# A raw tensor laid out by sample, channel and tile, and a last stage that reads 32 KB pieces with one DMA per unit

## The chip, the cores and the metric

The kernel runs on one core of a Trainium2 chip. The metric is the device time of one execution, in microseconds; less is better.

## The reference

The input has 8 samples of 32 channels of 512 x 512 float32. For every sample a small attention (mean over the image, a linear layer, softmax over 4) mixes four 3 x 3 kernels into one, and the sample is convolved with it. Then comes a batch norm over all samples and a ReLU:

```python
pooled = x.mean(axis=(2, 3))
att = jax.nn.softmax(pooled @ w_att.T + b_att, axis=1)
k_comb = jnp.einsum('bk,koiuv->boiuv', att, kernels)
out = jax.vmap(conv_one)(x, k_comb)          # 3 x 3, stride 1, SAME
mean = out.mean(axis=(0, 2, 3)); var = out.var(axis=(0, 2, 3))
scale = (gamma * lax.rsqrt(var + EPS))[None, :, None, None]
out = (out - mean[None, :, None, None]) * scale + beta[None, :, None, None]
return jnp.maximum(out, 0.0)
```

The batch norm needs the mean and the variance of the whole convolution before one output value can be written. The convolution's result, 268 MB, doesn't fit on the core, so it goes out to DRAM and is read back.

## The kernel before

**First stage.** An image is cut into 32 tiles (TILES) of 16 rows. TensorE computes a tile into four banks of PSUM with 128 partitions, a partition being one output channel and one of four quarters of the tile's values. ScalarE copies two halves of a tile into `raw_tile` (L413) and writes it to DRAM with one DMA (`write_raw`, L422): 128 partitions of 2048 floats, 8 KB each. VectorE makes the statistics. Loads of the input are issued from SyncE (SP), the raw writes from ScalarE. SP's DMAs run on queue q1, ScalarE's on q10; both queues use the same 16 DMA engines. A raw buffer is used again two tiles later, after its write has landed (`raw_written`).

**Last stage.** It works in 64 units (8 samples by UNITS = 8) of four output channels (QUAD) over a whole image. A unit is 4 channels x 32 tiles on the 128 partitions, partition 4t + c, and 8192 floats (32 KB) on each: the four quarters of that tile, 2048 floats each. So a unit is 4 MB. SP reads it into one of four slots (`read_tile`: two halves of `ahead`, and the buffers `head` and `rest`, which the first stage no longer needs). A slot is read again as soon as ScalarE has normalised the unit in it (`ring`, the wait on `normalised`). ScalarE normalises a unit in two halves, upper and lower eight rows of every tile, each by two activations (L499) that read a slot and write into the arena, and issues the writes of a half (`write`, L483). There is one output buffer per half; it is used again for the next unit after its writes have landed (`out_written`). The output buffer of half 0 lies over `raw_tile`, so the very first normalising also waits for all raw writes.

**The names the change touches.** `raws` are the two DRAM tensors that hold the convolution's result, with a row of PITCH floats. `read` (L299) issues four DMAs for a unit, one for each channel: 32 partitions (every fourth one), on each four quarters of 8 KB from four different rows of `raws`. `write` issues four DMAs for a half, one per channel: 32 partitions of 16 KB. Every DMA raises its semaphore by 16, so the waits count 16 x QUAD per unit or half.

Of the kernel before, what the change touches and what calls it, by code (L numbers as in the profile page):

```python
# [8 lines left out]
F32 = mybir.dt.float32  # L9
F32R = mybir.dt.float32r  # L10

P = 128
# [3 lines left out]
def dynamic_conv_batchnorm_relu(  # L16
# [25 lines left out]

    B, CI, H, W = x.shape
    K, CO, _, KS, _ = kernels.shape
    assert (CI, CO, KS) == (32, 32, 3) and K * CO == P
    TAPS = KS + 1
    X = W // 2
    WIN = 8
    TILES = H // (2 * WIN)
    LOADED = WIN // 2 + 1  # L50
    PAIRS = 2
    G = P // CI
# [6 lines left out]
    RING_IN = 4  # L59
    QUAD = 4  # L60
    UNITS = CO // QUAD
    STRETCH = WIN * X
    UNIT = QUAD * FLAT
    HALVES = 2
# [3 lines left out]
    with ExitStack() as ctx:  # L68
# [3 lines left out]
        def sem(name):  # L72
            return ctx.enter_context(nc.semaphore(name))
# [1 line left out]

        PITCH = TILES * WIN * X + 1024
        raws = [nc.dram_tensor(f"raw_conv{i}", [B // 2, P, PITCH], F32, kind="Internal").ap() for i in range(2)]

# [3 lines left out]
        flat_tile = arena[:, :, :].rearrange("p (s k) x -> p s (k x)", s=RING_OUT)  # L86
# [13 lines left out]
        def as_unit(tensor):  # L100
            flat = tensor[:, :, :, :].rearrange("p s w c -> p (s w c)").bitcast(F32)
            return flat[:, 0:UNIT]

        read_tile = [ahead[:, i, :] for i in range(2)] + [as_unit(head), as_unit(rest)]
# [38 lines left out]
        read_loaded = [sem(f"read_loaded{i}") for i in range(RING_IN)]  # L143
        out_written = [sem(f"out_written{i}") for i in range(RING_OUT)]
# [76 lines left out]
        def _(sp):  # L221
# [70 lines left out]


            def read(b, u, slot, i):
                src = raws[i][bass.ds(b - i * B // 2, 1), bass.ds(QUAD * G * u, QUAD * G), 0:TILES * STRETCH]
                src = src.rearrange("b (c q) (t x) -> (b c) t q x", c=QUAD, x=STRETCH)
                for c in range(QUAD):
                    dst = read_tile[slot][c:P:QUAD, :].rearrange("p (q x) -> p q x", q=G)
                    sp.dma_start(dst, src[c, :, :, :]).then_inc(read_loaded[slot], 16)  # L299

            for s in range(2):
                sp.wait_ge(raw_written[s], 16 * TILES // 2)
            for s in range(RING_IN):
                if s == 1:
                    sp.wait_ge(w_sum_chain, W_SUM_STEPS * B)
                if s == 2:
                    sp.wait_ge(pair_done, PAIRS * B * TILES)
                read(0, s, s, 0)
# [3 lines left out]
            def ring(b, v, next_b, next_v, i):  # L312


                for s in range(RING_IN):
                    u = UNITS * b + RING_IN * v + s

                    sp.wait_ge(normalised, 2 * HALVES * u + 2 * HALVES)
                    read(next_b, RING_IN * next_v + s, s, i)

            for i in range(2):
# [3 lines left out]
                b = (i + 1) * B // 2 - 1  # L325
# [1 line left out]
                if i == 0:  # L327
                    ring(b, 1, b + 1, 0, 1)
            for s in range(RING_OUT):
                sp.wait_ge(out_written[s], 16 * QUAD * B * UNITS)  # L330

        @block.gpsimd
        def _(pool):
# [35 lines left out]
        def _(act):  # L369
# [47 lines left out]
            def write_raw(b, t, slot, i):  # L417

                act.wait_ge(raw_copied, PAIRS * (TILES * b + t) + PAIRS)
                dst = raws[i][bass.ds(b - i * B // 2, 1), :, bass.ds(WIN * X * t, WIN * X)]  # L420
                dst = dst.rearrange("b p x -> (b p) x")
                act.dma_start(dst, raw_tile[:, slot, :, :].rearrange("p w x -> p (w x)")).then_inc(raw_written[slot], 16)  # L422


# [10 lines left out]
            def step(b, t, slot, i):  # L435
                n = TILES * b + t
                other = 1 - slot
                if not (fixed(t) and t == 0):
                    copy_pair(n - 1, 1, other)
                    write_raw(b, t - 1, other, i)  # L440
                last = fixed(n) and n == B * TILES - 1
                if not last:

                    if fixed(t) and t == TILES - 1:
                        split_head(b + 1, 0, other)
                    else:
                        split_head(b, t + 1, other)
                    copy_head(n + 1, other)
                pool_next(b, t, slot)
                if not fixed(n) or n >= 2:  # L450

                    act.wait_ge(raw_written[slot], 8 * (n - slot))
                    act.wait_ge(stats_done, PAIRS * n - 2)
                copy_pair(n, 0, slot)
                if fixed(t) and t == TILES - 1:
                    if not (fixed(b) and b == B - 1):
                        split_w_head(b + 1)
                    copy_pair(n, 1, slot)
                    write_raw(b, t, slot, i)
# [18 lines left out]
            def write(b, u, half):  # L478
                act.wait_ge(normalised, 2 * HALVES * (UNITS * b + u) + 2 * half + 2)
                dst = out[bass.ds(b, 1), bass.ds(QUAD * u, QUAD), :, :]  # L480
                dst = dst.rearrange("b c (t h r) x -> h (b c) t (r x)", t=TILES, h=HALVES)
                for c in range(QUAD):
                    act.dma_start(dst[half, c, :, :], flat_tile[c:P:QUAD, half, :]).then_inc(out_written[half], 16)  # L483

            def normalise(b, v, first=False):
                for s in range(RING_IN):

                    act.wait_ge(read_loaded[s], 16 * QUAD * (UNITS // RING_IN * b + v) + 16 * QUAD)
                    c = bass.ds(RING_IN * v + s, 1)
                    source = read_tile[s].rearrange("p (r f h w x) -> p h f r w x", r=2, f=2, h=HALVES, x=X)  # L490
                    for half in range(HALVES):
                        if not first or s > 0:

                            act.wait_ge(out_written[half], 16 * QUAD * (UNITS * b + RING_IN * v + s))
                        elif half == 0:
                            for i in range(2):
                                act.wait_ge(raw_written[i], 16 * B * TILES // 2)
                        for f in range(2):
                            nc.scalar.activation(norm_tile[:, half, f, :, :, :], source[:, half, f, :, :, :], ACT.Relu,  # L499
                                                 bias=unit_shift[:, c], scale=unit_scale[:, c]).then_inc(normalised, 1)  # L500
                        write(b, RING_IN * v + s, half)

            normalise(0, 0, first=True)
            normalise(0, 1)
            with act.Fori(1, B) as b:
                normalise(b, 0)
                normalise(b, 1)
# [284 lines left out]
```

## Time and profile before

| | |
|---|---|
| time, median of 3 runs | 4231.63 us (4230.94 to 4231.88) |
| profiled execution, its own time | 4230.76 us |
| its span, first to last instruction | 4228.9 us |
| PE busy | 2874.5 us (68% of the span) |
| ScalarE busy | 2719.1 us (64%) |
| VectorE busy | 2386.3 us (56%) |
| HBM read, written | 838.06 MB, 536.87 MB |
| packets on q1, q10 | 262992, 61440 |

The profile is one execution. Busy shares of engines are means over two stages that differ in everything; the rows below are therefore taken by stretches, in microseconds from the start of the span. A packet is one piece that a DMA engine moves, or a signal of a few bytes behind a DMA.

### The profile page before, as it was taken

The page shows a single profiled execution, that of the slowest core. Times are in us where ns is not written, and L with a number is a line of the kernel's source. Part 1 is how long each engine was busy: PE and PEld are TensorE (multiplying, and loading weights), DVE is VectorE, ACT ScalarE, POOL GpSimd, SP SyncE. Part 2 cuts the span into 40 slices and gives each one's busy share as a digit, 9 for nine tenths or more (in the row PEclk, how much of TensorE's full clock was granted, in tenths as well). Part 3 has the DMA queues.
Part 4 walks back from the last instruction along what each step waited for, and adds up shares of the span by engine and source line. Part 5 has one row for each costly group of instructions (what it writes and reads, how often), then busy time and mean ns, then how long its engine had stood idle before and what let it go on. Part 6 is the DMA issues. An engine that isn't in the chain of part 4 may idle for free.

```text
span 4228.9 us, 46249 instructions
## 1 busy us (share of the span) xinstructions
PE 2874.5 (68%) x12320; PEld 2316.0 (55%) x12320; DVE 2386.3 (56%) x2232; ACT 2719.1 (64%) x1826; POOL 4.5 (0%) x14
## 2 busy tenths in 40 slices
PE   0999999999999999999999999999100000000000
PEld 0888888888888888888888888888000000000000
DVE  1787878888887888888788888878100000000000
ACT  8777777777777777777777776555444444444444
POOL 0000000000000000000000000000000000000000
PEclk9999999999999999999999999999555555555555
DMA  9988888898898888889888887666999999999998
GB/s 373 298 290 296 290 294 293 276 309 290 280 305 294 293 290 296 290 280 306 295 293 291 294 291 237 200 201 236 405 428 429 428 428 428 427 428 429 428 429 355
DMA packets 324470, 1376.61 MB, mean 326 GB/s; under 512 B 62032, under 2 KB 62288, under 8 KB 209744
## 3 DMA queue, kind: packets, MB, share of 16 engines
q1 hardware_dynamic: 262992, 839.31, 57.6%
q10 hardware_dynamic: 61440, 536.92, 31.7%
q14 instruction: 29, 0.24, 0.0%
q8 instruction: 9, 0.15, 0.0%
HBM read 838.06 MB, written 536.87 MB: 325 GB/s over the span
## 4 chain that ended last, share of the span: by engine, by line
PE 68%; DMA 14%; ACT 4%; issue 4%; ACTq 3%; another core or an unknown queue 3%; SPq 2%; DVE 0%; DVEq 0%
PE ps L751 68%; DMA out_dram<-arena 6%; DMA rest<-raw_conv 5%; ACT arena L499 4%; ACTq L483 3%; SPq L299 2%; DMA ahead<-raw_conv 2%; DMA arena<-in_x_dram 2%; DVE sample_mv L622 0%; DVE rest L589 0%; DVE w_sum L573 0%; ACT arena L371 0%; SPq L226 0%; PE ps L721 0%
## 5 line engine op out<-in xcount | busy, mean ns | idle before, releaser
L751 PE MATMUL ps<-head,w_head 128*128 128x512 f32 x4096 | 1121.4, 395 | 10.4 <-DVE head L596 10.1
L751 PE MATMUL ps<-rest,w_head 128*128 128x512 f32 x4096 | 1120.6, 395 | 0.0
L751 PE MATMUL ps<-head,w_rest 128*128 128x512 f32 x4096 | 1120.5, 395 | 0.0
L589 DVE TENSOR_TENSOR rest<-x_tile,head 128x2560 fp32r<-128x2560 f32 x256 | 723.5, 2826 | 459.0 <-ACT head L388 457.8
L413 ACT ACTIVATE arena<-ps 128x1024 f32<-128x1024 f32 x512 | 520.2, 1016 | 571.3 <-PE ps L751 571.3
L751 PEld LDWEIGHTS ps<-head,w_head 128*128 128x128 f32 x4096 | 770.2, 188 | 196.0 <-issue 13.2
L751 PEld LDWEIGHTS ps<-head,w_rest 128*128 128x128 f32 x4096 | 770.6, 188 | 184.3 <-DVE w_rest L582 0.2
L751 PEld LDWEIGHTS ps<-rest,w_head 128*128 128x128 f32 x4096 | 769.0, 188 | 187.0 <-DVE rest L603 4.2
L388 ACT ACTIVATE head<-x_tile 128x2560 fp32r<-128x2560 f32 x256 | 644.3, 2517 | 177.8 <-ACT arena L413 173.5
L608 DVE BATCH_NORM_STATS2 stats<-arena 128x512 f32 (+1 forms) x1024 | 633.0, 681 | 14.4 <-ACT arena L413 6.6
L407 ACT ACTIVATE head<-head 64x2072 fp32r<-64x2072 f32 x256 | 496.6, 1940 | 8.1
L499 ACT ACTIVATE arena<-ahead,unit_shift,unit_scale 128x2048 f32<-128x2048 f32 x128 | 276.0, 2206 | 348.7 <-DMA ahead<-raw_conv 209.0
L371 ACT ACTIVATE arena<-arena 128x2048 f32<-128x2048 f32 x256 | 490.4, 1916 | 9.0 <-DMA arena<-in_x_dram 3.8
L599 DVE CAST rest<-rest 64x2072 fp32r<-64x2072 f32 x256 | 316.2, 1235 | 8.1
L603 DVE CAST rest<-rest 64x2072 fp32r<-64x2072 f32 x256 | 315.8, 1234 | 8.1
L596 DVE CAST head<-head 64x2072 fp32r<-64x2072 f32 x256 | 315.8, 1234 | 8.0
L499 ACT ACTIVATE arena<-rest,unit_shift,unit_scale 128x2048 f32<-128x2048 f32 x64 | 138.0, 2206 | 186.6 <-DMA rest<-raw_conv 130.7
L499 ACT ACTIVATE arena<-head,unit_shift,unit_scale 128x2048 f32<-128x2048 f32 x64 | 138.0, 2206 | 153.8 <-DMA out_dram<-arena 129.6
L721 PE MATMUL ps<-sums,ones 128*128 128x32 f32 x16 | 2.8, 256 | 81.9 <-ACT arena L371 81.9
L543 DVE TENSOR_SCALAR pooled<-ps 128x32 f32<-128x32 f32 x8 | 1.5, 192 | 84.6 <-PE ps L721 84.6
L721 PEld LDWEIGHTS ps<-sums,ones 128*128 128x128 f32 x16 | 3.1, 204 | 82.8 <-ACT arena L371 82.2
L371 ACT ACTIVATION_READ_ACCUMULATOR arena<-arena (+1 forms) x256 | 47.0, 183 | 0.0
(66 smaller groups left out, 116.9 us busy)
## 6 DMA issues: line engine op xcount, KB each, us to landing
arena<-in_x_dram SPq DMA_DIRECT2D x256, 1024.0 KB, 7.6
raw_conv<-arena ACTq DMA_DIRECT2D x256, 1024.0 KB, 5.9
out_dram<-arena ACTq DMA_DIRECT2D x512, 512.0 KB, 9.0
x_tile<-in_x_dram SPq DMA_DIRECT2D x2040, 128.0 KB, 2.6
ahead<-raw_conv SPq DMA_DIRECT2D x128, 1024.0 KB, 43.2
head<-raw_conv SPq DMA_DIRECT2D x64, 1024.0 KB, 43.9
rest<-raw_conv SPq DMA_DIRECT2D x64, 1024.0 KB, 44.1
x_tile<-in_x_dram SPq DMA_DIRECT2D x512, 64.0 KB, 2.7
```

The source lines that it names most:

```text
L371: nc.scalar.activation(arena[:, slot, :], arena[:, slot, :], ACT.Copy, accum_out=sums[:, bass.ds(c, 1)]).then_inc(pool_summed, 1)
L388: nc.scalar.activation(split_view(head, slot), x_view(slot), ACT.Copy).then_inc(head_ready, 1)
L407: nc.scalar.activation(to, of, ACT.Copy).then_inc(odd_head_low_ready, 1)
L413: nc.scalar.activation(raw_tile[:, slot, 4 * half:4 * half + 4, :].rearrange("p w c -> p (w c)"), ps[:, bank:bank + 2, :].rearrange("p a n ...
L483: act.dma_start(dst[half, c, :, :], flat_tile[c:P:QUAD, half, :]).then_inc(out_written[half], 16)
L499: nc.scalar.activation(norm_tile[:, half, f, :, :, :], source[:, half, f, :, :, :], ACT.Relu, bias=unit_shift[:, c], scale=unit_scale[:, c ...
L589: nc.vector.tensor_tensor(split_view(rest, slot), x_view(slot), split_view(head, slot).bitcast(F32), ALU.subtract).then_inc(rest_ready, 1)
L596: nc.vector.tensor_copy(to, of).then_inc(odd_head_up_ready, 1)
L599: nc.vector.tensor_copy(to, of).then_inc(odd_rest_ready, 1)
L603: nc.vector.tensor_copy(to, of).then_inc(odd_rest_ready, 1)
L608: last = nc.vector.bn_stats(stats[:, bass.ds(4 * t + 2 * half + a, 1), :].rearrange("p o s -> p (o s)"), raw_tile[:, slot, 4 * half + 2 * ...
L751: last = nc.tensor.matmul(ps[:, 4 * slot + bank, :], w[:, s, :], part[:, slot, 2 * bank:2 * bank + 2, at:at + X], start=(i == 0 and s == 0 ...
```

## The change

The raw tensor's rows are now output channels instead of partitions. In a row, each tile has a block of 32 KB and 1 KB of padding (BLOCK = UNIT + 256 floats), and the four quarters of the tile stand in it side by side. The raw writes go there: 128 partitions as 32 channels by 4 quarters, each 8 KB as before, the four of a channel adjoining. A unit's read takes one piece of 32 KB for each of the 128 partitions, in one DMA of 4 MB instead of four of 1 MB. A half's output goes out in one DMA of 2 MB instead of four of 512 KB, still in pieces of 16 KB. The waits count accordingly. Nothing is computed otherwise.

```diff
@@ -75,8 +75,9 @@
 
 
 
-        PITCH = TILES * WIN * X + 1024
-        raws = [nc.dram_tensor(f"raw_conv{i}", [B // 2, P, PITCH], F32, kind="Internal").ap() for i in range(2)]
+        BLOCK = UNIT + 256
+        PITCH = TILES * BLOCK + 1024
+        raws = [nc.dram_tensor(f"raw_conv{i}", [B // 2, CO, PITCH], F32, kind="Internal").ap() for i in range(2)]
 
 
 
@@ -292,11 +293,9 @@
 
 
             def read(b, u, slot, i):
-                src = raws[i][bass.ds(b - i * B // 2, 1), bass.ds(QUAD * G * u, QUAD * G), 0:TILES * STRETCH]
-                src = src.rearrange("b (c q) (t x) -> (b c) t q x", c=QUAD, x=STRETCH)
-                for c in range(QUAD):
-                    dst = read_tile[slot][c:P:QUAD, :].rearrange("p (q x) -> p q x", q=G)
-                    sp.dma_start(dst, src[c, :, :, :]).then_inc(read_loaded[slot], 16)
+                src = raws[i][bass.ds(b - i * B // 2, 1), bass.ds(QUAD * u, QUAD), 0:TILES * BLOCK]
+                src = src.rearrange("b c (t x) -> t (b c) x", x=BLOCK)[:, :, 0:UNIT]
+                sp.dma_start(read_tile[slot], src).then_inc(read_loaded[slot], 16)
 
             for s in range(2):
                 sp.wait_ge(raw_written[s], 16 * TILES // 2)
@@ -327,7 +326,7 @@
                 if i == 0:
                     ring(b, 1, b + 1, 0, 1)
             for s in range(RING_OUT):
-                sp.wait_ge(out_written[s], 16 * QUAD * B * UNITS)
+                sp.wait_ge(out_written[s], 16 * B * UNITS)
 
         @block.gpsimd
         def _(pool):
@@ -417,8 +416,8 @@
             def write_raw(b, t, slot, i):
 
                 act.wait_ge(raw_copied, PAIRS * (TILES * b + t) + PAIRS)
-                dst = raws[i][bass.ds(b - i * B // 2, 1), :, bass.ds(WIN * X * t, WIN * X)]
-                dst = dst.rearrange("b p x -> (b p) x")
+                dst = raws[i][bass.ds(b - i * B // 2, 1), :, bass.ds(BLOCK * t, UNIT)]
+                dst = dst.rearrange("b o (q x) -> (b o) q x", q=G)
                 act.dma_start(dst, raw_tile[:, slot, :, :].rearrange("p w x -> p (w x)")).then_inc(raw_written[slot], 16)
 
 
@@ -478,20 +477,19 @@
             def write(b, u, half):
                 act.wait_ge(normalised, 2 * HALVES * (UNITS * b + u) + 2 * half + 2)
                 dst = out[bass.ds(b, 1), bass.ds(QUAD * u, QUAD), :, :]
-                dst = dst.rearrange("b c (t h r) x -> h (b c) t (r x)", t=TILES, h=HALVES)
-                for c in range(QUAD):
-                    act.dma_start(dst[half, c, :, :], flat_tile[c:P:QUAD, half, :]).then_inc(out_written[half], 16)
+                dst = dst.rearrange("b c (t h r) x -> h t (b c) (r x)", t=TILES, h=HALVES)
+                act.dma_start(dst[half, :, :, :], flat_tile[:, half, :]).then_inc(out_written[half], 16)
 
             def normalise(b, v, first=False):
                 for s in range(RING_IN):
 
-                    act.wait_ge(read_loaded[s], 16 * QUAD * (UNITS // RING_IN * b + v) + 16 * QUAD)
+                    act.wait_ge(read_loaded[s], 16 * (UNITS // RING_IN * b + v) + 16)
                     c = bass.ds(RING_IN * v + s, 1)
                     source = read_tile[s].rearrange("p (r f h w x) -> p h f r w x", r=2, f=2, h=HALVES, x=X)
                     for half in range(HALVES):
                         if not first or s > 0:
 
-                            act.wait_ge(out_written[half], 16 * QUAD * (UNITS * b + RING_IN * v + s))
+                            act.wait_ge(out_written[half], 16 * (UNITS * b + RING_IN * v + s))
                         elif half == 0:
                             for i in range(2):
                                 act.wait_ge(raw_written[i], 16 * B * TILES // 2)
```

On SP's queue, at the end of the first stage and the start of the ring, this stood before (`ahead`, `head` and `rest` are the slots; the semaphores that a row waits for are in brackets):

```order
L299 DMA ahead<-raw_conv 32x4x2048 [waits raw_written1,raw_written0]
L299 DMA ahead<-raw_conv 32x4x2048 x3
L299 DMA ahead<-raw_conv 32x4x2048 [waits w_sum_chain]
L299 DMA ahead<-raw_conv 32x4x2048 x3
L299 DMA head<-raw_conv 32x4x2048 [waits pair_done]
L299 DMA head<-raw_conv 32x4x2048 x3
L299 DMA rest<-raw_conv 32x4x2048 x4
```

And this stands there now, together with the first reads of the ring:

```order
L298 DMA ahead<-raw_conv 128x1x8192 [waits raw_written1,raw_written0]
L298 DMA ahead<-raw_conv 128x1x8192 [waits w_sum_chain]
L298 DMA head<-raw_conv 128x1x8192 [waits pair_done]
L298 DMA rest<-raw_conv 128x1x8192
L321 UNCONDITIONAL_BRANCH [waits raw_written1,raw_written0]
L321 ISA
L298 ISA [waits normalised]
L298 DMA ahead<-raw_conv 128x1x8192
```

The waits stand where they stood; each slot has one row where it had four.

On ScalarE's queue, from the last raw write into the last stage, before:

```order
L422 DMA raw_conv<-arena 128x2048 [waits raw_copied]
L475 ACT_TABLE_LOAD
L475 ACTIVATE by_channel<-by_channel 128x32 [waits varsum_ready]
L499 ACTIVATE arena<-ahead,unit_shift,unit_scale 128x2x4x256 [waits raw_written0,raw_written1,read_loaded0,scale_ready]
L499 ACTIVATE arena<-ahead,unit_shift,unit_scale 128x2x4x256
L483 DMA out_dram<-arena 32x4096 [waits normalised]
L483 DMA out_dram<-arena 32x4096 x3
L499 ACTIVATE arena<-ahead,unit_shift,unit_scale 128x2x4x256 x2
L483 DMA out_dram<-arena 32x4096 [waits normalised]
L483 DMA out_dram<-arena 32x4096 x3
L499 ACTIVATE arena<-ahead,unit_shift,unit_scale 128x2x4x256 [waits out_written0,read_loaded1]
```

And now:

```order
L421 DMA raw_conv<-arena 32x4x2048 [waits raw_copied]
L474 ACT_TABLE_LOAD
L474 ACTIVATE by_channel<-by_channel 128x32 [waits varsum_ready]
L497 ACTIVATE arena<-ahead,unit_shift,unit_scale 128x2x4x256 [waits raw_written0,raw_written1,read_loaded0,scale_ready]
L497 ACTIVATE arena<-ahead,unit_shift,unit_scale 128x2x4x256
L481 DMA out_dram<-arena 32x4x4096 [waits normalised]
L497 ACTIVATE arena<-ahead,unit_shift,unit_scale 128x2x4x256 x2
L481 DMA out_dram<-arena 32x4x4096 [waits normalised]
L497 ACTIVATE arena<-ahead,unit_shift,unit_scale 128x2x4x256 [waits out_written0,read_loaded1]
```

Two activations and one DMA now make a half, where there were two and four; the waits before them are the same.

## Rows read from the trace of the kernel before

**Rows 1.** The page: the span, and its 40 equal slices for clock, DMA and GB/s

```profile
span 4228.9 us, 46249 instructions
...
PEclk9999999999999999999999999999555555555555
DMA  9988888898898888889888887666999999999998
GB/s 373 298 290 296 290 294 293 276 309 290 280 305 294 293 290 296 290 280 306 295 293 291 294 291 237 200 201 236 405 428 429 428 428 428 427 428 429 428 429 355
```

**Rows 2.** Busy time by stretches: engines' busy us and count, clock, DMA share, GB/s

```profile
1000.00:2900.00 1900.00, 1899.77 (x8152) 1530.62 (x8151) 1569.49 (x1442) 1375.48 (x979) 0.00 (x0) 1.00 0.83 277
...
3100.00:3300.00 200.00, 0.00 (x0) 0.00 (x0) 0.00 (x0) 86.25 (x40) 0.00 (x0) 0.50 1.01 429
...
3900.00:4100.00 200.00, 0.00 (x0) 0.00 (x0) 0.00 (x0) 86.69 (x41) 0.00 (x0) 0.50 1.01 428
...
4180.00:4229.00 49.00, 0.00 (x0) 0.00 (x0) 0.00 (x0) 20.22 (x10) 0.00 (x0) 0.50 0.64 272
```

**Rows 3.** ScalarE in order of time, from the last raw write: start us, us, what

```profile
2971.92 0.34 ACTq L422 DMA_DIRECT2D raw_conv<-arena  x1
...
2984.70 4.31 ACT L499 ACTIVATE arena<-ahead,unit_shift,unit_scale 128x2048 f32<-128x2048 f32 x2 [4.05 <-DVE unit_shift L698]
2989.05 2.51 ACTq L483 DMA_DIRECT2D out_dram<-arena  x4
...
3001.63 4.31 ACT L499 ACTIVATE arena<-ahead,unit_shift,unit_scale 128x2048 f32<-128x2048 f32 x2 [5.72 <-DMA out_dram<-arena]
3005.97 2.42 ACTq L483 DMA_DIRECT2D out_dram<-arena  x4
...
3018.57 4.31 ACT L499 ACTIVATE arena<-head,unit_shift,unit_scale 128x2048 f32<-128x2048 f32 x2 [4.63 <-DMA out_dram<-arena]
...
3047.97 2.45 ACTq L483 DMA_DIRECT2D out_dram<-arena  x4
```

**Rows 4.** DMA queues from 3100 to 4100: packets, MB, share of 16 engines

```profile
DMA packets 49063, 428.01 MB, mean 428 GB/s; under 512 B 9780, under 2 KB 9780, under 8 KB 9780
...
q1 hardware_dynamic: 29603, 215.62, 51.1%
q10 hardware_dynamic: 19456, 212.36, 49.9%
```

**Rows 5.** DMA queues from 3000 to 3100

```profile
q10 hardware_dynamic: 2265, 24.79, 58.2%
q1 hardware_dynamic: 2480, 18.02, 42.7%
```

**Rows 6.** Waits from 3100 to 4200: us in total, times, longest

```profile
ACT arena L499 <- DMA ahead<-raw_conv: 209.0, 24, 12.0
ACT arena L499 <- DMA out_dram<-arena: 190.1, 44, 5.8
ACT arena L499 <- DMA rest<-raw_conv: 122.2, 13, 11.8
```

**Rows 7.** The four output DMAs issued from 4214.2 to 4216.4, to their landing

```profile
DMA to landing us min/median/max: 2.9/3.8/4.5
```

**Rows 8.** The four output DMAs issued from 3006.0 to 3007.8

```profile
DMA to landing us min/median/max: 6.4/8.6/10.7
```

**Rows 9.** SP in order of time, the read issued at 3048.11

```profile
3048.11 2.96 SPq L299 DMA_DIRECT2D rest<-raw_conv  x4
```

**Rows 10.** The raw write issued at 2971.9

```profile
DMA to landing us min/median/max: 10.6/10.6/10.6
```

**Rows 11.** The page's DMA issues: KB each, median us to landing

```profile
raw_conv<-arena ACTq DMA_DIRECT2D x256, 1024.0 KB, 5.9
```

## The prediction

> **What bounds the kernel now.** I read the slices of the span first [rows 1]. They show two stages. In the first 28 slices TensorE's clock is at its upper level; a stretch of it has PE busy for 1899.77 of 1900 us while the DMA engines still have 17% to spare [rows 2]. In the last twelve PE does nothing and the DMA engines are full: share 1.01 and 428 or 429 GB/s in stretch after stretch, with ScalarE busy for 86 of 200 us [rows 2]. So the last stage is bound by what 16 DMA engines can move, and the change touches little else. It begins at 2984.70 [rows 3], ends with the span, and moves 64 units of 4.19 MB in and 4.19 MB out. At 428 GB/s a unit costs 8.389 / 0.428 = 19.6 us. Only the end of it is loose: from 4180 the share is 0.64 over 49 us, 17.6 us unused [rows 2].
>
> Next the queues. From 3100 to 4100 q1 (reads) had 215.62 MB, which is 26321 pieces of 8 KB, in 51.1% of 16 x 1000 us: 0.311 us a piece with its share of the signals. q10 (writes) had 212.36 MB, 12961 pieces of 16 KB, in 49.9%: 0.616 us [rows 4]. The rest of the packets are the signals that follow each DMA, one on each engine. Setting 0.010 us for a signal as my estimate (one to eight reads, one to two writes), the pieces are 0.3095 and 0.611 us. The second 8 KB costs 0.3015 us, so the fixed part is 0.008 us and a piece of 32 KB should take 0.3095 + 3 x 0.3015 = 1.214 us.
>
> Then who goes when both queues have work. From 3000 to 3100 q10 moved 24.79 MB and q1 18.02 MB. In bytes that is 1.38 to 1; in packets it is 2265 to 2480 [rows 5]. **So the engines alternate by pieces, not by bytes**, and the queue with the larger pieces gets the larger share. This decides the case.
>
> **The change, part by part.** *Fewer pieces.* Per unit and engine there are 32 reads of 0.3095, 16 writes of 0.611 and 12 signals: 19.80 us, against 19.6 elapsed, since the share reads 1.01. After: 8 x 1.214 + 16 x 0.611 + 3 signals = 19.52, and 19.33 if the same overlap of 1% holds; I take 19.4. No row has a piece of 32 KB, so the bounds are 19.3 (all fixed parts gone, overlap kept) and 19.6 (nothing won). The gain is 0.2 us a unit, 13 us in all.
>
> The Trainium skill (DMA: Bandwidth & Descriptors, Bandwidth) has 341 GB/s for 1 MB and 425 for 16 MB in one DMA, which would make the merging itself worth much. The trace already has 428 GB/s with 1 MB and 512 KB DMAs, because others are queued behind each. By the same page's ceiling of 435 GB/s a unit could not go below 19.3 us, an estimate from its figure that agrees with the lower bound above.
>
> *Fewer issues.* ScalarE's four issues of a half take 2.4 to 2.5 us in a row [rows 3], one about 0.6. This is idle time of an engine that is not the bound, and matters only where a write is waited for (below). SP's issues fall from 256 to 64 and are never waited for by themselves.
>
> *Turns.* Now a unit takes 36 turns of reads (32 pieces, 4 signals) and 24 of writes. Reads are what lags: in 3100 to 4200 ScalarE waits longest for a read unit (209.0 + 122.2 us against 190.1 for a write) [rows 6]. Four reads deep, their queue is never empty, so the engines never idle. Afterwards a unit takes 9 turns of reads and 18 of writes. A whole unit is read in the turns of one written half, so reads run ahead, fill all four slots, and each next read is asked for only when a slot comes free. What lags then is the writes, and only two can be open. Their loop is what I must price.
>
> *The loop of a half.* Normalising takes 4.31 us and the issue starts 0.04 later [rows 3]. With no reads about, the first DMA of a half lands 2.9 us after its issue [rows 7], of which its own two pieces are 1.22, so issue and landing cost about 1.65. The next normalising starts some 0.1 after the landing: the last of four is issued near 3007.8, lands at most 10.7 us later, and ScalarE starts at 3018.57 [rows 3, 8]. Fixed: 4.31 + 0.04 + 1.65 + 0.1 = 6.1 us. The eight pieces of the half add 4.9: 11.0 us alone. Each read piece that gets between adds 1.214. The slot's read is asked for at the same moment as the second half's write (SP issues at 3048.11, ScalarE at 3047.97 [rows 3, 9]), so with all 8 read pieces in between the loop is 11.0 + 9.7 = 20.7 us, above the 19.4 of work. One piece less gives 19.5, and the work bounds again.
>
> How many get in is open. With reads streaming, the first DMA of a half lands 6.4 us after its issue, not 2.9 [rows 7, 8]: 3.5 us, of which two or three turns are its own alternation, so about eight reads already stood committed ahead of it. Whether that is eight pieces or 64 KB I can't tell (9.7 or 2.4 us with the new pieces). It cuts both ways: a write issued 0.14 us before the read may have pieces committed ahead of it; one that meets a running read waits longer. I take the middle of 19.4 and 20.7, **20.1 us a unit**, the range of this term being 19.4 to 21.2 (half a microsecond for engines that don't run in step, since a half is done when the slowest is).
>
> *Start of the stage.* The last raw tile is written beside the reads of slots 2 and 3, at 2971.92, and lands 10.6 us later, 2982.5, before ScalarE needs its buffer at 2984.70 [rows 3, 10]. Beside 32 KB pieces its 8 pieces take 8 x (0.31 + 1.214) = 12.2, plus 1.65 and 2.4 of committed reads: 2988.2. The first normalising waits for it: +3.6 us (0 to 11, by the two readings of what is committed).
>
> *First stage.* The raw writes keep their 128 pieces of 8 KB, with another row pitch. Their landing is 5.9 us at the median [rows 11] and a buffer is wanted again two tiles later, far more; so 0. Without that cover each late write would hold up ScalarE's copy and then PE.
>
> **The sum.** Start 2988.3; two halves with one issue between, 4.35 + 0.6 + 4.31, release unit 0 at 2997.6. 59 more releases at 20.1: 4183.5. Unit 60: 4203.6. Units 61 to 63 have no reads beside them: 3 x 11.0, 4236.6. The last write: 0.04 + 1.65 + 4.9, and 0.4 to the end: 4243.6. So the idle 17.6 us of today's end shrink, and the loop takes back more. Against the span of 4228.9 that is +14.7; the profiled run lay 1.86 above its span and 0.87 below the median of 4231.63, so 4243.6 + 1.9 + 0.9 = **4246 us**, 0.35% slower. Break-even is 20.1 - 14.7 / 60 = 19.86 us a unit. A measurement of this kernel tells about 0.2% (8.5 us) from no change.
>
> **Rivals.**
> 1. *The engines stay full* (faster). Write pieces stand committed ahead of the read often enough, the loop stays under the work: 60 x 0.7 = 42 us less than the forecast, 4204. For it: the missing piece is a single one out of eight, and the committed work that [rows 7, 8] show. Against: only two writes deep, any lateness is lost. The Trainium skill (DMA: Bandwidth & Descriptors, Queues, rings and completion order) says that an engine drains a whole packet, typically 9 to 17 descriptors, before it switches rows; then a half's pieces would pass as one and this rival would be the outcome. The packet counts [rows 5] speak for turns of one piece, and I give that reading little. Chance 0.24.
> 2. *The loop is always fully mixed* (slower by more). 20.7 to 21.2 us a unit: 60 x 0.6 to 60 x 1.1 more than the forecast, 4282 to 4312. Chance 0.18.
> 3. *The pieces are cut* into 8 KB again on the way. Then reads keep 33 turns against 18, still lag, and the engines stay full as now: 12 signals become 3, 0.09 us a unit, 4226 to 4232. Chance 0.08.
> 4. *The new addresses are slower*, in the 33 KB steps of the raw tensor or in the one write over four channels 1 MB apart. Every 1% on the pieces is 12.4 us; 3% would give 4270 or more. Both kinds of address run at 428 GB/s now with other steps. Chance 0.05.
>
> The forecast itself, loop of 19.6 to 20.6, 4216 to 4276, has 0.45.
>
> **How the numbers follow.** Faster by over 0.2% (under 4223): rival 1, and the part of the forecast under 19.75, 0.28. Within 0.2%: rival 3 and loops of 19.75 to 20.0, 0.18. Slower: the rest, 0.54. The range leaves out the lowest tail of rival 1 and the upper part of rival 2: 4206 to 4288. The likeliest case alone has 4216 to 4276.
>
> **What would show it.** The forecast is right where the packets of the last stage fall from about 49,000 to 22,000 in a millisecond; ScalarE waits for writes almost alone, and hardly for reads; the DMA share in mid-stage falls to about 0.97; a read of 4 MB lands within 10 to 18 us of its issue; the stage starts 3 to 4 us late; the first stage is as it was. Wrong: a share of 1.01 and 430 GB/s up to the end (rival 1), waits for reads as now with 8 KB packets (rival 3), or pieces longer than 1.22 us (rival 4). The weak step is the number of read pieces inside the write loop: one piece is 1.2 us a unit, 73 us in all.

## The result: 3.5% slower

The changed kernel takes 4380.59 us (median of 4 runs, 4376.57 to 4383.10), the kernel before 4231.28 beside it: a ratio of 1.0354, 95% interval 1.0342 to 1.0366. The forecast had the right sign and a tenth of the size. The profiled execution has a span of 4374.7 us, 145.8 more than before.

The slices of the page answer to [rows 1]. The first 27 or so are as they were, up to the clock's fall. The last stage is longer and no longer at 428 GB/s:

```profile
span 4374.7 us, 44713 instructions
...
PEclk9999999999999999999999999996555555555555
DMA  9888988888898898888888876669999999999998
GB/s 366 294 294 285 299 291 295 289 295 292 277 309 292 272 311 295 289 292 294 294 278 305 293 256 202 202 215 402 396 374 375 368 373 367 385 378 370 377 377 367
```

By stretches (columns as in [rows 2]) the first stage has not moved: 1899.66 us of PE against 1899.77, the same 277 GB/s. In the last one the DMA share has fallen from 1.01 to between 0.91 and 0.94, for instance:

```profile
1000.00:2900.00 1900.00, 1899.66 (x8148) 1529.87 (x8147) 1568.69 (x1443) 1374.87 (x978) 0.00 (x0) 1.00 0.83 277
...
3300.00:3500.00 200.00, 0.00 (x0) 0.00 (x0) 0.00 (x0) 75.43 (x36) 0.00 (x0) 0.50 0.91 370
...
3700.00:3900.00 200.00, 0.00 (x0) 0.00 (x0) 0.00 (x0) 77.62 (x36) 0.00 (x0) 0.50 0.93 376
```

The queues from 3100 to 4100, beside [rows 4]. There are 19372 packets instead of 49063, so the pieces are as large as intended. q1's 188.22 MB are 5744 pieces of 32 KB in 48.0% of 16 x 1000 us, 1.337 us each. q10's 16 KB pieces still cost 0.616:

```profile
DMA packets 19372, 376.19 MB, mean 376 GB/s; under 512 B 2155, under 2 KB 2155, under 8 KB 2155
...
q1 hardware_dynamic: 6464, 188.22, 48.0%
q10 hardware_dynamic: 12907, 187.96, 44.2%
```

And the waits from 3100 to 4200, beside [rows 6]. ScalarE no longer waits for any read; it waits for its own writes, and for longer than for everything together before:

```profile
ACT arena L497 <- DMA out_dram<-arena: 682.2, 100, 13.4
```

One cycle of the last stage, ScalarE in order of time (start us, us, what, idle before and its releaser), and SP's row beside it:

```profile
3613.86 4.31 ACT L497 ACTIVATE arena<-ahead,unit_shift,unit_scale 128x2048 f32<-128x2048 f32 x2 [13.28 <-DMA out_dram<-arena]
3618.34 0.55 ACTq L481 DMA_DIRECT2D out_dram<-arena  x1
3619.01 4.31 ACT L497 ACTIVATE arena<-ahead,unit_shift,unit_scale 128x2048 f32<-128x2048 f32 x2 [0.84 <-DMA out_dram<-arena]
3623.49 0.55 ACTq L481 DMA_DIRECT2D out_dram<-arena  x1
3636.57 4.31 ACT L497 ACTIVATE arena<-ahead,unit_shift,unit_scale 128x2048 f32<-128x2048 f32 x2 [13.25 <-DMA out_dram<-arena]
3641.05 0.55 ACTq L481 DMA_DIRECT2D out_dram<-arena  x1
...
3618.20 23.25 SPq L298 DMA_DIRECT2D ahead<-raw_conv  x2
```

At 3618.17 the second half of a unit is normalised, and that one event asks for both the read of the freed slot (3618.20) and the write of the half (3618.34). The write, 2 MB, lands 18.2 us after its issue and the read, 4 MB, 17.7 after its own. In the last microseconds of the kernel, with no reads about, a write of 2 MB lands in 6.6. The three rows, in this order, of the trace's times to landing:

```profile
DMA to landing us min/median/max: 18.2/18.2/18.2
DMA to landing us min/median/max: 17.7/17.7/17.7
DMA to landing us min/median/max: 6.6/6.6/6.6
```

Only when that write has landed, at 3636.57, can the next second half be normalised.

That the two take equal turns can be seen in the cycle before, whose read is issued at 3595.38 and whose write at 3595.51. The rows are the queues in stretches of 2 us: 3596 to 3598, 3598 to 3600 and, both queues, 3602 to 3604. A piece counts with its whole time where it starts, so a share can pass 100%:

```profile
q1 hardware_dynamic: 16, 0.52, 116.7%
...
q1 hardware_dynamic: 16, 0.52, 70.5%
...
q1 hardware_dynamic: 16, 0.52, 60.9%
q10 hardware_dynamic: 17, 0.28, 32.5%
```

From 3602 on each of the 16 engines starts about one read piece and one write piece in 2 us (16 and 18 also from 3606 to 3608 and from 3608 to 3610). Before that two read pieces an engine go alone: q10 starts none until 3600, 4.5 us after the write's issue. And those first pieces are long, 116.7% and 70.5% of 32 us for 16 each, 2.33 and 1.41 us, where the later ones take 1.22.

When the next second half can be normalised (3636.57) the read is over, and q10 holds one more half, 4.9 us of pieces; then the engines are empty until the next write and the next read have been issued. The 5 us stretches around 3618 show it: a full one, one with a share of 0.73 and 256 GB/s, and the one in which the next read starts:

```profile
3610.00:3615.00 5.00, 0.00 (x0) 0.00 (x0) 0.00 (x0) 1.14 (x1) 0.00 (x0) 0.50 1.03 439
3615.00:3620.00 5.00, 0.00 (x0) 0.00 (x0) 0.00 (x0) 4.16 (x3) 0.00 (x0) 0.50 0.73 256
3620.00:3625.00 5.00, 0.00 (x0) 0.00 (x0) 0.00 (x0) 3.33 (x2) 0.00 (x0) 0.50 0.85 324
```

The start and the end of the stage, ScalarE again:

```profile
2974.39 0.55 ACTq L421 DMA_DIRECT2D raw_conv<-arena  x1
...
2982.90 0.23 ACT L474 ACTIVATE by_channel<-by_channel 128x32 f32<-128x32 f32 x1 [6.65 <-DVE by_channel L679]
2991.75 4.32 ACT L497 ACTIVATE arena<-ahead,unit_shift,unit_scale 128x2048 f32<-128x2048 f32 x2 [8.62 <-DMA raw_conv<-arena]
...
2996.69 4.31 ACT L497 ACTIVATE arena<-ahead,unit_shift,unit_scale 128x2048 f32<-128x2048 f32 x2 [0.63 <-ACT arena L497]
...
4307.29 4.31 ACT L497 ACTIVATE arena<-rest,unit_shift,unit_scale 128x2048 f32<-128x2048 f32 x2 [13.05 <-DMA out_dram<-arena]
...
4329.74 4.31 ACT L497 ACTIVATE arena<-ahead,unit_shift,unit_scale 128x2048 f32<-128x2048 f32 x2 [12.90 <-DMA out_dram<-arena]
```

Unit 0 is released at 3001.0 (2996.69 + 4.31) and unit 59 at 4311.6: (4311.6 - 3001.0) / 59 = **22.2 us a unit**, against 19.6 before.

### The profile page after: what moved, and what is told of

The parts are those of the page before. It is cut to its first block, busy times and chain, and to the rows that moved or that the text cites. A ratio compares the mean times of both kernels' runs of the same rounds, so it can differ in the third digit from the quotient of the medians.

```text
span 4374.7 us, 44713 instructions
## 1 busy us (share of the span) xinstructions
PE 2875.7 (66%) x12320; PEld 2316.2 (53%) x12320; DVE 2386.4 (55%) x2232; ACT 2721.2 (62%) x1826; POOL 4.5 (0%) x14
## 4 chain that ended last, share of the span: by engine, by line
PE 64%; DMA 27%; ACT 4%; issue 3%; DVE 1%; ACTq 0%; SPq 0%; DVEq 0%
PE ps L749 64%; DMA out_dram<-arena 25%; ACT arena L497 4%; DMA arena<-in_x_dram 2%; DVE rest L587 0%; DMA raw_conv<-arena 0%; DVE sample_mv L620 0%; ACT head L387 0%; DVE stats L606 0%; DVE rest L597 0%; ACTq L481 0%; ACT arena L412 0%; DVE rest L601 0%; DVE w_sum L571 0%; ACT arena L370 0%
## 6 DMA issues: line engine op xcount, KB each, us to landing
ahead<-raw_conv SPq DMA_DIRECT2D x32, 4096.0 KB, 17.5
head<-raw_conv SPq DMA_DIRECT2D x16, 4096.0 KB, 17.5
rest<-raw_conv SPq DMA_DIRECT2D x16, 4096.0 KB, 17.5
```

## The experiments

Three theories. *Turns*: pieces of two queues alternate on the engines, the reads' larger pieces make the writes wait, and the loop of a written half becomes the bound. *Addresses*: the new raw layout slows the pieces. *Merging*: single large DMAs are at fault, of a read or of a written half. All runs are timed against the kernel before on the same chip.

**Smaller read pieces, everything else kept** (`e1_read8`, and `e2_read16` with PARTS = 2):

```diff
-                src = src.rearrange("b c (t x) -> t (b c) x", x=BLOCK)[:, :, 0:UNIT]
-                sp.dma_start(read_tile[slot], src).then_inc(read_loaded[slot], 16)
+                src = src.rearrange("b c (t x) -> t (b c) x", x=BLOCK)
+                for k in range(PARTS):          # PARTS = 4
+                    piece = slice(k * UNIT // PARTS, (k + 1) * UNIT // PARTS)
+                    sp.dma_start(read_tile[slot][:, piece], src[:, :, piece]).then_inc(read_loaded[slot], 16)
```

> The changed kernel with its raw layout and its one write per half, but a unit is read by four DMAs, one for each quarter: pieces of 8 KB again. Turns theory (the queue with the larger pieces takes the DMA engines, reads run ahead, and the two open writes become the bound): reads need 36 turns a unit against 18 for writes and lag as before the change, so the loop falls from 22.3 us a unit to the 19.6 us of work, time 4222 to 4235. Address theory (the new rows and the 33 KB steps slow the pieces): at least 4350, since the addresses are the same. Merging theory (one 2 MB write instead of four of 512 KB costs the time): at least 4350.

Measured: 4223.50 us, ratio 0.998 (0.997 to 0.999).

> As the changed kernel, with a unit read by two DMAs of 16 KB pieces. Turns theory: reads and writes need 18 turns each; a half that is written beside reads takes 8 x 0.611 + 8 x 0.611 = 9.8 us instead of 14.6, and its loop, 22.3 measured in the changed kernel, falls by 4.8 to 17.5 us, under the 19.5 us of work. Time 4215 to 4232. Address and merging theories: at least 4350.

Measured: 4213.78 us, ratio 0.9956 (0.9939 to 0.9973), 167 us less than the changed kernel by this edit alone, and 1 us under the range expected. Addresses and the merged write are out: both kernels have the new layout and the single write. The merged read is not, since this edit splits it together with its pieces; `e10_ratio` below settles that. The queues of the 16 KB version from 3100 to 4100:

```profile
q1 hardware_dynamic: 14804, 215.67, 50.4%
q10 hardware_dynamic: 14770, 215.23, 50.3%
...
ACT arena L500 <- DMA out_dram<-arena: 586.5, 108, 6.1
```

The last row is its only wait in mid-stage. ScalarE waits for writes for 586.5 us here too, nearly as in the slow kernel, and it costs nothing: 50.4% and 50.3% are full engines. That the bytes are equal proves no turns, for every unit read is also written: the changed kernel has 188.22 and 187.96 MB. The turns show in short stretches. From 3610 to 3612 each queue starts 26 pieces of 16 KB (0.43 MB), where the changed kernel had 16 pieces of 32 KB beside 17 of 16. The 8 KB version waits for reads and for writes, as before the change.

**Four writes again** (`e3_write4`): the changed kernel with the old `write`.

> The changed kernel with reads of 32 KB pieces in one DMA, but four write DMAs per half as before the change. Turns theory: reads still run ahead, the write loop still bounds, and three more issues of 0.6 us lie before the last of the four; 4370 to 4460, no recovery. Merging theory: back to 4225 to 4250.

Measured: 4404.03 us, ratio 1.0407 (1.0390 to 1.0424). As by turns: merging the writes was not the loss but a gain, here of 23 us.

**No padding** (`e5_nopad`): `BLOCK = UNIT`.

> The changed kernel without the 1 KB of padding behind a tile's block: tiles are 32 KB apart in a row instead of 33 KB. Turns theory: turns and pieces are the same, so within 1% of the changed kernel, 4340 to 4425, unless even steps slow the pieces, which would show in their number per time when both queues are full. Address theory: a clear move, up or down, by over 1%.

Measured: 4377.84 us, ratio 1.0344 (1.0327 to 1.0362); the interval overlaps the changed kernel's. The padding of 1 KB does nothing measurable here.

**A later read** (`e6_late_read`):

```diff
-                    sp.wait_ge(normalised, 2 * HALVES * u + 2 * HALVES)
+                    sp.wait_ge(normalised, 2 * HALVES * u + 2 * HALVES + 2)
```

> The changed kernel, but a slot is read again only after the first half of the next unit has been normalised, so that the read no longer starts together with the write of a second half. Turns theory: the read then meets the write of the next first half, whose pieces alternate with it in the same way, and that half's loop bounds with 21 to 22.5 us a unit; 4300 to 4395. Moment theory (it is the two starting at once that costs): 19.5 us a unit, 4210 to 4240.

Measured: 4382.02 us, ratio 1.0356 (1.0338 to 1.0373). The picture is the same with the halves exchanged: now the first half's write meets the read. Which write it meets does not matter here; by turns, a whole unit of reads fits into those of either.

**A third output buffer** (`e7_third`; ScalarE's loop is written out, so that half number h uses buffer h mod 3):

```diff
-    RING_OUT = 2
+    RING_OUT = 3
...
+            third_flat = x_tile[:, :, :, :].rearrange("p s v w -> p (s v w)")[:, 0:2 * FLAT]
...
+                if h >= RING_OUT:
+                    act.wait_ge(out_written[buf], 16 * (h // RING_OUT))
```

> The changed kernel, reads of 32 KB pieces, with a third output buffer for a written half (in the first stage's input buffer, which is free by then), so that three writes can be open. Turns theory: the pieces and their turns stay, but while one half is turned round (about 6 us) two others, 9.8 us of pieces alone, stand in the queue; the engines don't run dry, 19.4 to 19.6 us a unit instead of 22.3, time 4205 to 4225. Long-piece theory (a read piece of 32 KB is slow by itself: 48.0% of 16 x 1000 us for 5744 pieces is 1.337 us in the changed kernel, against 1.214 worked out): 8 x 1.337 + 9.8 = 20.5 us a unit stays, 4270 to 4295.

Measured: 4241.35 us, ratio 1.0026 (1.0017 to 1.0036). With the pieces and turns of the changed kernel, 139 of its 149 us are back, nearly all because three writes may be open instead of two. A small part can come from the loop written out: a write is now issued 0.03 us after its half is normalised, not 0.17, which over 60 units makes some 8 us as an estimate. But neither number came out: the time lies between the ranges of the two theories. From 3300 to 3500, and the queues from 3100 to 4100:

```profile
3300.00:3500.00 200.00, 0.00 (x0) 0.00 (x0) 0.00 (x0) 86.25 (x40) 0.00 (x0) 0.50 1.00 417
...
q1 hardware_dynamic: 7197, 209.62, 50.6%
q10 hardware_dynamic: 14406, 209.82, 49.7%
```

The engines are full (1.00) and move 417 GB/s, not 428. The 209.62 MB are 6397 pieces, 50.6% of 16 x 1000 us, 1.266 us each. So a read piece is at the mean longer than the 1.214 worked out, though less than the 1.337 of the changed kernel. Here too the first of a read is the long one (from 3616 to 3618, 15 pieces at 94.0% of 32 us, 2.0 us each), and here some reads are issued while another is open, as at 3614.58 and 3626.27.

**The same ratio without a large piece** (`e10_ratio`): reads of 16 KB as in `e2_read16`, and writes in two DMAs of 8 KB pieces.

```diff
-                act.dma_start(dst[half, :, :, :], flat_tile[:, half, :]).then_inc(out_written[half], 16)
+                for k in range(2):
+                    rows = slice(k * FLAT, (k + 1) * FLAT)
+                    act.dma_start(dst[half, :, :, rows], flat_tile[:, half, rows]).then_inc(out_written[half], 16)
```

> The fast version with reads in 16 KB pieces (4213.8), but a written half goes out in two DMAs of 8 KB pieces. No piece is of 32 KB; only the ratio of two to one between read and written pieces is that of the changed kernel. Turns theory: a whole unit is again read in the turns of one half, the write loop bounds, 22.2 us a unit as in the changed kernel; 4350 to 4400 if read pieces are also lengthened, 4310 to 4350 if they stay at 0.611 us. Size theory (it is 32 KB as such that is slow): as with 16 KB reads, 4213 to 4235.

Measured: 4378.73 us, ratio 1.0347 (1.0330 to 1.0364): the slow kernel again, to 2 us. No piece in its last stage is over 16 KB, and its reads and its written halves are two DMAs each, so neither the size of the pieces nor a merged DMA is needed for the loss. It is the ratio of the pieces that costs. Its queues from 3100 to 4100:

```profile
q1 hardware_dynamic: 12944, 188.49, 48.3%
q10 hardware_dynamic: 25870, 188.35, 45.0%
```

11504 read pieces of 16 KB in 48.3% take 0.672 us each, where `e2_read16` has 13164 in 50.4%, 0.613. Over the 16 of a unit and engine that is 16 x 0.06 = 1.0 us, and in the changed kernel 8 x (1.337 - 1.214) = 1.0 us; the 1.214 was worked out, and the later pieces of the cycle above have 1.22. So the lengthening too is about the same at either size, and in the cycle shown all of it sits in the first two pieces of a read on each engine (1.1 + 0.2 us). It is not there every time: at 3127 to 3130 in the changed kernel, where writes were running as the read began, the first 16 pieces took 40.4% of 48 us, 1.21 each. Why a first piece takes longer these runs don't show.

**The old kernel with one of the parts** (`e4_before_write1`: the kernel before with the merged write; `e8_before_third`: with the third buffer).

> The kernel before with only the writes of a half merged into one DMA; old raw layout, reads of 8 KB pieces in four DMAs. Turns theory: 36 read turns against 18, reads still lag, engines stay full; six signals and issues less: 4222 to 4234. Merging theory: over 4300.

Measured: 4219.64 us, ratio 0.9978 (0.9969 to 0.9988). That part of the change is worth about 11 us by itself, 2 us under the range expected, at a rate in mid-stage that has not moved.

> The kernel before with nothing changed but a third output buffer. Turns theory: reads lag there and their queue is never empty, so a third open write finds the engines full; only the end of the stage may shrink by a few us: 4218 to 4232. If writes were a bound before too, more than 20 us less.

Measured: 4227.73 us, ratio 0.9991 (0.9981 to 1.0000), by the interval at most 8 us less. A third open write is worth 139 us where writes bound and next to nothing where reads lag. ScalarE's loop is written out here as in `e7_third`; by itself that brings nothing to the kernel before either.

**The version that beats both** (`e9_read16_third`): 16 KB reads and the third buffer.

> Reads in two DMAs of 16 KB pieces, as in the fastest run so far (4213.8), and the third output buffer. Turns theory: the engines were full in mid-stage already (1.01, 430 GB/s), so only the start and the end of the stage can gain: 4203 to 4214.

Measured: 4207.71 us, ratio 0.9945 (0.9928 to 0.9961). Its interval overlaps that of `e2_read16`, so the third buffer's share of it is not settled; against the kernel before both are clear. In mid-stage the rate is 431 GB/s against 428:

```profile
3300.00:3500.00 200.00, 0.00 (x0) 0.00 (x0) 0.00 (x0) 87.15 (x41) 0.00 (x0) 0.50 1.01 431
```

## Why the prediction was wrong, point by point

**The bound.** Right: only the last stage moved, and the first is as it was.

**Alternation by pieces.** Right, and the decisive reading of the trace [rows 5]; the 2 us stretches show it directly, and `e1_read8`, `e2_read16` and `e10_ratio` bear it out. The other reading, that of the Trainium skill (DMA: Bandwidth & Descriptors, Queues, rings and completion order), is that an engine drains a packet of typically 9 to 17 descriptors of one row before it switches. It would have let the eight pieces of a half pass together. The trace does not agree at these sizes: from 3602 to 3604 the 16 engines started 16 read pieces and 17 write pieces, and the same about from 3606 to 3610.

**The regime.** Right: waits for reads vanish, waits for writes take their place, a read lands in 17.5 us at the median. The signs named for it came out further than forecast, a share of 0.91 to 0.94 for 0.97, and 19372 packets for 22,000. One sign named for rival 4 came out too, pieces longer than 1.22 us (1.337). It does not mean slower addresses: `e2_read16` reads at the same ones in 0.613 us, and the length sits in the first pieces of a read.

**The loop of a half, the step that failed.** "I take the middle of 19.4 and 20.7, 20.1 us a unit, the range of this term being 19.4 to 21.2." It is 22.2. Two things were wrong in it. First the choice. The fully mixed end, 20.7, followed from the row in which SP and ScalarE issue at the same event. Against it stood only that the write, issued first, might have pieces committed ahead of the read, and no row showed that. In the changed kernel the read is issued first (3618.20 and 3618.34), committed work counts against the write (two read pieces an engine go ahead of it in the cycle shown), and the write lands 0.6 us after the read that started with it, so all eight read pieces are in the loop. Second the end itself. The fixed part was right: 1.65 + 4.9 = 6.55 us, and the last writes land in 6.6. But beside reads 17.9 at the median (18.2 in the cycle shown) was 6.55 + 9.7 = 16.3 in my sum. About 1.0 of the missing 1.6 are the longer read pieces, 8 x 0.12; where the other 0.6 comes from is not shown.

**The sum with that one number.** I had 4243.6 for the span, the trace 4374.7, 131.1 more. 59 units x (22.21 - 20.1) = 124.5; unit 60 the same, 4311.6 to 4334.05, 2.3; the release of unit 0 at 3001.0 for 2997.6, 3.4; from there to the end 40.65 for 40.0, 0.7. Together 130.9. So the three units without reads and the end were right to a microsecond, and one term, multiplied by 60, carried the miss.

**The start.** Expected 3.6 us late. Now the first normalising ends its wait for the raw write at 2991.75; by the step from `by_channel` to it in the kernel before (2980.43 to 2984.70, 4.27) it would have begun at 2987.17. So 4.6 late. The other 2.5 us were there already when the last raw tile was written (2974.39 for 2971.92), and they are no effect I can claim: with the same first stage `e3_write4` and `e5_nopad` write it at 2972.60 and 2972.65, and `e6_late_read` at 2976.32.

**Fewer pieces.** Expected 0.2 us a unit. The idle stretch in each cycle hides it in the changed kernel, but it is in the runs with full engines: 428 GB/s with 8 KB reads, 430 or 431 with 16 KB.

**Fewer issues.** I gave it weight only where a write is waited for; in the kernel before with the merged write alone (`e4_before_write1`) it brought 11 us. Most of it lies at the end of the stage, where writes are waited for: from 4190 to 4200 its DMA share is 1.00, where the kernel before has 0.61.

**The range** stopped at 4288 because rival 2, the fully mixed loop, was itself bounded by 21.2 and half left out. The mechanism had been named with its sign; a chance of 0.18 for it was too low, and its price even at the upper end 60 us too small.

## What to carry to other kernels

When two DMA queues are busy at once, count turns and not bytes: the queue with the larger pieces gets the larger share, and the one with more turns per unit of work lags. See to it that the one that lags is the one with the deep ring; here reads had four slots and writes two. Before pieces or DMAs are made larger on one side, write down the loop of the other side's buffer with all of the first side's pieces in it, and take that end of the estimate unless a row speaks for less.

## What the runs showed of the hardware

- The DMA engines alternated between two queues piece by piece, with pieces from 8 to 32 KB: in 2 us, 16 pieces of 32 KB and 17 of 16 KB started in the changed kernel, 26 and 26 of 16 KB in `e2_read16`; for 8 KB pieces it rests on the packet counts of [rows 5]. A 2 MB write landed in 6.6 us alone and in 18.2 beside a read of 32 KB pieces.
- Reads that start anew for every unit cost about 1.0 us more a unit and engine than reads that stream, with pieces of 16 KB and of 32 KB alike. In the cycle shown it is the first two pieces that are longer, 2.33 and 1.41 us where the later ones take 1.22.
- A write issued 0.13 us behind a read started its first pieces 4.5 us after its issue, behind two read pieces of 32 KB on each engine.
- A DMA's issue did not grow with its size: 0.54 us for the 4 MB read and 0.55 for the 2 MB write, where one of 512 KB took 0.6. A raw write of 1 MB whose DRAM side has three dimensions took 0.55 to issue, and 0.34 with two.
- Going from 8 to 16 KB a read piece raised the full rate from 428 to 430 or 431 GB/s.
